# A graph layer on one core: 24 dense batches and 259 gathered groups in place of 25 and 253

**Profile.** One profiled execution on the slowest core, in us unless ns is written; L12 is line 12 of the kernel. 1 busy time (PEld: TensorE's weight loads), 2 busy tenths in 40 slices (PEclk: granted clock), 3 DMA queues, 4 the chain that ended last, 5 costly groups with the idle time before them and its releaser, 6 DMA issues.

```text
span 1477.7 us, 29054 instructions
## 1 busy us (share of the span) xinstructions
PE 1432.3 (97%) x10079; PEld 1182.0 (80%) x10079; DVE 1082.5 (73%) x3644; ACT 560.1 (38%) x1099; POOL 1001.9 (68%) x1065
## 2 busy tenths in 40 slices
PE   7968999999999999999999999999999999999997
PEld 3447888888878888888888788888888888888874
DVE  5777877788777878778788777787766677767742
ACT  4764443443333434334344334333333233323310
POOL 2247777777767777767777767677777777777770
PEclk7987999999999999999999999999999999999998
DMA  7562223222322253223132222342222222222220
GB/s 253 186 190 81 71 71 90 70 87 69 87 72 67 69 185 87 69 86 87 50 86 75 67 83 69 97 144 56 56 67 63 62 62 62 62 69 61 61 63 27
DMA packets 95630, 126.32 MB, mean 85 GB/s; under 512 B 21136, under 2 KB 72839, under 8 KB 95485
## 3 DMA queue, kind: packets, MB, share of 16 engines
q0 software_dynamic: 32384, 66.39, 17.2%
q1 hardware_dynamic: 62222, 57.05, 12.0%
q10 hardware_dynamic: 878, 1.02, 0.2%
HBM read 98.69 MB, written 25.68 MB: 84 GB/s over the span
## 4 chain that ended last, share of the span: by engine, by line
PE 90%; DVE 6%; issue 1%; DMA 1%; ACT 1%; DVEq 0%; POOL 0%; SPq 0%; ACTq 0%; POOLq 0%
PE ps L684 39%; PE ps L668 24%; PE ps L654 13%; PE ps L703 6%; PE ps L701 3%; PE ps L591 1%; DVE arena L1059 1%; PE ps L700 1%; DVE lhot L1061 1%; DVE acc L1125 1%; PE ps L691 1%; DMA own_hT<-work 0%; PE ps L589 0%; DVE work L1150 0%; ACT arena L829 0%
## 5 line engine op out<-in xcount | busy, mean ns | idle before, releaser
L531 POOL DMA_INDIRECT rows<-message_table,idx x1012 | 978.4, 967 | 381.5 <-issue 266.3
L829 ACT CAST arena<-ps 128x500 f16<-128x500 f32 x900 | 468.9, 582 | 788.4 <-PE ps L668 785.6
L684 PE MATMUL ps<-mem,arena 128*120 128x384 bf16 x3675 | 674.0, 329 | 2.4 <-DVE mem L1155 2.4
L1059 DVE TENSOR_SCALAR arena<-iota_j,jkey 128x400 bf16<-128x400 f16 (+2 forms) x1800 | 492.1, 333 | 109.6 <-PE ps L668 109.0
L684 PEld LDWEIGHTS ps<-mem,arena 128*120 128x120 f16 x3675 | 481.3, 135 | 94.6 <-issue 4.2
L668 PE MATMUL ps<-arena,lhot 128*128 128x200 bf16 (+2 forms) x3600 | 439.9, 274 | 18.4 <-ACT arena L829 10.5
L668 PEld LDWEIGHTS ps<-arena,lhot 128*128 128x128 bf16 x3600 | 351.4, 106 | 71.4 <-ACT arena L829 21.5
L1061 DVE TENSOR_TENSOR lhot<-ps,lkey 128x512 bf16<-128x512 f32 x448 | 303.2, 677 | 0.0
L1125 DVE TENSOR_TENSOR acc<-ps,acc 128x20 f32 (+1 forms) x703 | 133.8, 190 | 229.9 <-PE ps L654 141.6
L654 PEld LDWEIGHTS ps<-onehot,rows 128*128 128x128 f32 x2024 | 255.6, 194 | 10.6 <-issue 6.4
L654 PE MATMUL ps<-onehot,rows 128*128 128x27 f32 x2024 | 249.8, 264 | 5.8 <-DVE acc L1125 5.8
(11 more groups left out here) (107 smaller groups left out, 338.7 us busy)
## 6 DMA issues: line engine op xcount, KB each, us to landing
rows<-message_table,idx POOLq DMA_INDIRECT x1012
message_table<-work SPq DMA_DIRECT2D x49, 192.0 KB, 2.0
work<-message_table SPq DMA_DIRECT2D x21, 448.0 KB, 4.3
kept_planes<-work SPq DMA_DIRECT2D x14, 672.0 KB
mem<-kept_planes SPq DMA_DIRECT2D x14, 672.0 KB, 5.7
own_hT<-work SPq DMA_DIRECT2D x49, 64.0 KB, 1.7
work<-own_hT SPq DMA_DIRECT2D x49, 64.0 KB
xr<-in_x_dram SPq DMA_DIRECT2D x48, 64.0 KB, 2.1
```

The costliest lines, as they stand in the source:

```text
L531: pool.indirect_dma_start(out=rows[:, g % SLOTS, u, :], out_offset=None, in_=table_rows, in_offset=bass.IndirectOffsetOnAxis(ap=idx[:, g, ...
L684: m = pe.matmul(psQ[q % 2][0:BG * WG, 0:3 * D], counts[q % 2][:, c * MC + e, :], planes[:, c * MC + e, :, :].rearrange("p v d -> p (v d)") ...
L829: act.copy(counts[q % 2][:, half * HH:(half + 1) * HH, k * WG:(k + 1) * WG], psB[m % 3][:, 0:HH * WG].rearrange("p (h w) -> p h w", w=WG)) ...
L1059: dve.tensor_scalar(jhot[:, i % HOTS, JAT[u]:JAT[u] + HB * w], iota_j[w][:, :], float(t * HB * w), jkey[:, g, u:u + 1], ALU.add, ALU.is_equal)
```

**Timings so far.**

| | before |
|---|---|
| measured, median of 3 | 1482.64 us |
| the profiled execution's own time | 1480.01 us |
| its span in the profile | 1477.7 us |
| TensorE matmul busy | 1432.3 us (97%) |
| TensorE weight load busy | 1182.0 us (80%) |
| VectorE busy | 1082.5 us (73%) |
| GpSimd busy | 1001.9 us (68%) |
| ScalarE busy | 560.1 us (38%) |
| TensorE's share of the chain that ended last | 90% |

**Task.**

```python
h = maximum(layernorm(x), 0)
for t in range(3):                                 # edge types
    msg = relu(h[src] @ W_e[t].T + b_e[t])
    msg = where(edge_type == t, msg, 0)
    parts[t] = segment_sum(msg, dst, 6250)
agg = concat([relu(h), parts[0], parts[1], parts[2]], axis=1)
for t in range(3):                                 # node types
    updated = where(node_type == t, agg @ W_n[t].T + b_n[t], updated)
out = x + updated + h
```

**Patch.** One batch fewer, and one block of edge rows with both kinds.

`BATCHES` goes from 25 to 24, so ND falls from 150 to 144 and NS, the number of gathered groups, rises from 253 to 259. In the prologue the edges lie in four blocks of up to 128 rows, one group to a row. Before, blocks 0 and 1 held the gathered groups and 2 and 3 the dense ones. Now 259 gathered groups need three blocks: block 2 holds MS = 3 gathered groups, followed by the first XD = 18 dense ones, and block 3 the other 126. The blocks that are prepared for gathering are thus three (`SB_ = 3`), and two transposition turns are added (one for indices, one for keys). The functions that take the turned blocks get the place of their part in a block (`S_AT`, `D_AT`).

```diff
-BATCHES = 25
+BATCHES = 24
...
-    SB_ = 2
-    FIRST = (0, P, GD, GD + P)
-    COUNT = (P, GD - P, P, ND - P)
+    SB_ = 3
+    MS = GD - 2 * P
+    XD = -(-(ND - P) // BG) * BG
+    FIRST = (0, P, 2 * P, 2 * P + MS + XD)
+    COUNT = (P, P, MS + XD, ND - XD)
+    S_AT = ((0, P), (0, P), (0, MS))
+    D_AT = ((MS, XD), (0, ND - XD))
...
-        SETS = "AAAAAADDDADADDA"
-        IDX, LOW, KEY, PAIR, OK, TYP = 4, 6, 7, 9, 13, 14
-        TURN_AT = (22, 24, 26, 28, 30, 32, 34, 36, 41, 42, 44, 45, 46)
+        SETS = "AAAAAAADDDDADADDA"
+        IDX, LOW, KEY, PAIR, OK, TYP = 4, 7, 8, 11, 15, 16
+        TURN_AT = (22, 24, 26, 28, 30, 31, 32, 34, 36, 41, 42, 43, 44, 45, 46)
...
-            pool.memset(e_src[:, 1:GB:2, :], 0).then_inc(pads, 1)
+            pool.memset(e_src[:, 2:GB, :], 0).then_inc(pads, 1)
...
             def take(m):
...
-                b, to = (m - IDX, idx) if m < LOW else ((m - PAIR) // 2, jkey)
-                n = COUNT[b] if m < LOW else COUNT[SB_ + b]
-                act.copy(to[:, b * P:b * P + n, :].rearrange("p g u -> p u g"),
-                         psE[m % 2][:, :].rearrange("p (u g) -> p u g", u=TPG)[:, :, 0:n]).then_inc(turn_a, 1)
+                if m < LOW:
+                    (a, n), to = S_AT[m - IDX], idx[:, (m - IDX) * P:(m - IDX) * P + S_AT[m - IDX][1], :]
+                else:
+                    b = (m - PAIR) // 2
+                    (a, n), to = D_AT[b], jkey[:, b * XD:b * XD + D_AT[b][1], :]
+                act.copy(to.rearrange("p g u -> p u g"),
+                         psE[m % 2][:, :].rearrange("p (u g) -> p u g", u=TPG)[:, :, a:a + n]).then_inc(turn_a, 1)
...
             sp_b = slice(0, SB_)
-            de_b = slice(SB_, GB)
+            de_b = slice(2, GB)
...
             def take_key(b):
-                dve.tensor_copy(*taken(KEY + b, key[:, FIRST[b]:FIRST[b] + COUNT[b], :], COUNT[b])).then_inc(turn_d, 1)
+                dve.tensor_copy(*taken(KEY + b, key[:, b * P:b * P + S_AT[b][1], :], S_AT[b])).then_inc(turn_d, 1)
...
             dve.tensor_tensor(own, own, ident[:, :].unsqueeze(1).to_broadcast([P, T, D]), ALU.add)
+            take_key(2)
             relu(SHARED + 8)
```

More of the change, by code:

```diff
@@ L62, in build @@
     EW = GB * GE
-    SB_ = 2
-    FIRST = (0, P, GD, GD + P)
-    COUNT = (P, GD - P, P, ND - P)
+    SB_ = 3
[5 more added lines that the diff above has]
+    D_AT = ((MS, XD), (0, ND - XD))
     assert D == P and NR and ER and GF == G - 1 and GB == 4 and NB == MC * 7 and NB < HB
     assert 5 * EW <= T * NA and SLOTS >= GB and OFF[-1] + WS == WG and BG * WG <= 128 and T * HB * WS < 2048
-    assert SLOPE * G * 1.0 <= N and P < GD <= 2 * P and P < ND <= 2 * P
+    assert SLOPE * G * 1.0 <= N and 0 < MS < P and 0 < XD < P and MS + XD <= P and ND - XD <= P
     table = nc.dram_tensor("message_table", [NB * P, TD], F32, kind="Internal").ap()
@@ L500, in _ @@
             pool.memset(xb[:, NF * D:NB * D], 0.0).then_inc(xpad, 1)
-            pool.memset(e_src[:, 1:GB:2, :], 0).then_inc(pads, 1)
-            pool.memset(e_typ[:, 1:GB:2, :], PAD_TYPE).then_inc(pads, 1)
-            pool.memset(e_dst[:, 1:GB:2, :], FAR).then_inc(pads, 1)
+            pool.memset(e_src[:, 2:GB, :], 0).then_inc(pads, 1)
+            pool.memset(e_typ[:, 2:GB, :], PAD_TYPE).then_inc(pads, 1)
+            pool.memset(e_dst[:, 2:GB, :], FAR).then_inc(pads, 1)
             for b in (0, 2):
-                pool.iota(bound[:, b:b + 2], [[P, 2]], base=FIRST[b], channel_multiplier=1,
+                pool.iota(bound[:, b:b + 2], [[FIRST[b + 1] - FIRST[b], 2]], base=FIRST[b], channel_multiplier=1,
                           allow_small_or_imprecise_dtypes=True).then_inc(consts, 1)
@@ L1062, in dense_hot, with taken @@
                                   lkey[:, g, :].unsqueeze(2).to_broadcast([P, TPG, P]), ALU.is_equal).then_inc(dhot_ok, 1)
-            def taken(m, to, n):
+            def taken(m, to, at):
                 dve.wait_ge(turn_t, m + 1)
-                return to.rearrange("p g u -> p u g"), psE[m % 2][:, :].rearrange("p (u g) -> p u g", u=TPG)[:, :, 0:n]
+                a, n = at
+                return to.rearrange("p g u -> p u g"), psE[m % 2][:, :].rearrange("p (u g) -> p u g", u=TPG)[:, :, a:a + n]
             def take_low():
@@ L1071, in take_low @@
                 dve.tensor_scalar(col_s[:, 0:GD], got[0:1, 0:GD], float(LEFT), None, ALU.add)
-                dve.tensor_scalar(col_d[:, :, 0:BG], got[0:1, 2 * P:2 * P + ND].rearrange("p (b k) -> p b k", k=BG),
-                                  float(LEFT), None, ALU.add).then_inc(turn_d, 1)
+                for b, (a, n) in enumerate(D_AT):
+                    m = dve.tensor_scalar(col_d[:, b * XD // BG:(b * XD + n) // BG, 0:BG],
+                                          got[0:1, (2 + b) * P + a:(2 + b) * P + a + n].rearrange("p (b k) -> p b k", k=BG),
+                                          float(LEFT), None, ALU.add)
+                m.then_inc(turn_d, 1)
             def take_key(b):
-                dve.tensor_copy(*taken(KEY + b, key[:, FIRST[b]:FIRST[b] + COUNT[b], :], COUNT[b])).then_inc(turn_d, 1)
+                dve.tensor_copy(*taken(KEY + b, key[:, b * P:b * P + S_AT[b][1], :], S_AT[b])).then_inc(turn_d, 1)
             def take_low_bits(b):
-                n = COUNT[SB_ + b]
-                to, at = taken(PAIR + 2 * b + 1, lkey[:, b * P:b * P + n, :], n)
+                to, at = taken(PAIR + 2 * b + 1, lkey[:, b * XD:b * XD + D_AT[b][1], :], D_AT[b])
                 dve.tensor_scalar(to, at, 1.0, None, ALU.add).then_inc(turn_d, 1)
```

**Effect.** New time over old: 0.9718, so faster.

The changed kernel takes 1441.24 us, the median of 8 runs (1436.96 to 1445.01), against 1482.57 us for the kernel before in the same sessions (8 runs, 1478.08 to 1486.74). The ratio is 0.9718, with a 95% interval of 0.9699 to 0.9738: 41.3 us less, and 39 to 45 us by the interval. The profiled execution took 1446.61 us, 5 us above its median, where that of before lay 2.6 us under its own. The two traces stand 33 us apart for this reason, and not 41.

A forecast was written before the change was run, and what follows sets the result against it. TensorE set the pace before, GpSimd in much of the middle after. TensorE alone gave 1482.6 - 42 = 1440 us; a span near 1442 us, plus 3 to 5 us and a few for alternating waits, made 1449 us (1439 to 1464).

The forecast's parts named there:

- GpSimd as the pacemaker: Middle of the kernel: GpSimd's gathers, 5.09 us a group, would outlast TensorE's work per gathered step and set the pace.
- TensorE's work per gathered step: Gathered steps: TensorE's work would fall from about 5.2 to 4.9 us a step, under a group's gathers.
- The case against the gain: Gathers and tail: gathers slowed to 1.29 us and a tail kept at 38 us would give about 1480 us.
- A start that was right by luck: First gather: GpSimd would start near 104 us, so 1036 gathers back to back would end near 1424 us.
- TensorE's terms: Removed dense batch: products at 0.183 us and counting matmuls at 0.122 us, 44.6 us together.
- The added groups: Six more gathered groups on TensorE: 24 matmuls of 0.123 us, 3.0 us added.
- TensorE's own sum: TensorE's path over the whole kernel: about 42 us less, which alone would give 1440 us.
- The prologue: Before the gathers: a third block in three VectorE operations and two more turns would add 2 to 3 us.

**Why the prediction was right in its number and wrong in its pacemaker.**

**The main cause.** The time fell by 41.3 us, from 1482.57 to 1441.24 us, because a batch of dense work went from TensorE's path at the cost of six cheap gathered groups. With the batch left out and no groups added, the kernel took 1437.86 us, 44.9 us less than before. The six groups and the larger prologue put 3.4 us of that back, with an uncertainty of several microseconds (the intervals of the two ratios, 0.9699 to 0.9738 and 0.9666 to 0.9738, overlap). The forecast was 1449 us with a range of 1439 to 1464 us, and faster: right, near the lower edge of the range. Errors of size that went against each other, told below, helped the number.

**The step that failed: GpSimd as the pacemaker.** The prediction let TensorE's work per gathered step fall from 5.2 to 4.9 us, under the 5.09 us of a group's four gathers, and added about 9 us to TensorE's own 1440 us for that and for the prologue. The rate of the gathers was right (1036 in 1320.6 us, 5.10 us a group). TensorE's was not: from the first to the last gathered matmul the steps took 1352.2 us for 253 groups before and 1312.6 us for 259 after, 5.34 and 5.07 us a step. With a quarter of the gathers left out, where GpSimd is in nobody's way, TensorE still needed 5.05 us a step, and the kernel took 1440.03 us, 1.2 us less than with all of them and within the noise. So TensorE's work per step was 5.05 us and not 4.9, level with the gathers. Through most of the kernel it stayed the later of the two: the matmuls of a group began 8 to 12 us after its last gather, with the data in place. The prediction gave no working for its 5.2 and 4.9 us. The stretch of the kernel before would have served: 1352.2 us less some 38 us for the batch and plus 5 us for six groups, over 259 steps, is 5.09 us.

**The case against the gain was not met.** The prediction named what would keep the time near 1480 us: gathers of 1.29 us and 38 us behind the last one. The gathers took 1.27 us, and behind the last stood 22.0 us (1422.9 to 1444.8), near the 15 to 20 us of the prediction. With GpSimd close ahead of TensorE, fewer groups are in store when the gathers end.

**A start that was right by luck.** The prediction read from the count of gathers between 100 and 160 us that GpSimd starts near 104 us, and let 1036 gathers end near 1424 us. In the kernel before the first gather stood at 93.5 us. A gather in that stretch was busy for 46.88/44 = 1.07 us, and not for 0.967, so that the count misled. The end at 1422.9 us agrees only because the profiled execution of the changed kernel happened to start its gathers at 102.3 us; with a seventh of the products left out, and the same prologue, they ran from 94.6 to 1413.8 us.

**The sizes of TensorE's terms.** The prediction shared each group's busy time out over its matmuls: 0.183 us a product, 0.122 us a counting matmul, 44.6 us for the batch. The chain of work of the changed kernel shows what a matmul takes of the engine's time when it follows another (start us, us, what):

```profile
712.45 0.81 PE ps L674 x8
713.26 1.14 PE ps L690 x7
714.40 0.81 PE ps L660 x8
715.20 0.81 PE ps L674 x8
716.02 3.41 PE ps L690 x21
```

That is 3.41/21 = 0.162 us a product, 0.81/8 = 0.101 us a counting matmul, and 0.81 us a gathered group. The Trainium skill's page "TensorE: Matmul & The Clock Gate", section "Back-to-back issue gap", has N/2.4 + 2.5 ns for an isolated matmul of N columns at 2.4 GHz, the clock granted in this stretch (1.00), which makes an estimate of 162.5 ns for the 384 columns of a product. The trace agrees. The page adds that in a stream of weight loads and matmuls the spacing falls below that at large N, and this is not seen here, where every product has its own load.

The busy time divided by the count was 13 and 21% above the spacing for products and counting matmuls. The lower clock of some stretches is not the reason: from 240 to 1240 us of the changed kernel the granted clock was 1.00, and the products still had 507.47/2775 = 0.183 us. The timeline shows the reason (start us, us, instruction):

```profile
702.44 1.31 PE L690 MATMUL ps<-mem,arena 128*120 128x384 bf16 x7
703.59 0.97 PE L674 MATMUL ps<-arena,lhot 128*128 128x200 bf16 x8
704.39 0.98 PE L660 MATMUL ps<-onehot,rows 128*128 128x27 f32 x8
```

Seven products are busy for 1.31 us, but the next group starts 1.15 us after their start. The eight counting matmuls are busy for 0.97 us, and the next group starts after 0.80 us. A matmul of one kind overlaps the first one of the next kind, and the busy time of each kind counts that overlap: 1.31/7 = 0.187 and 0.97/8 = 0.121 us.

By spacing, the batch is 147 x 0.162 + 144 x 0.101 = 38 us and not 44.6. TensorE's whole busy time, in which an overlap counts once, says the same: with the batch left out it fell from 1432.3 to 1393.4 us, by 38.9 us. What filled it up to the measured 44.9 us is in part idle time, which fell from 45.4 to 41.4 us (41.5 us in the changed kernel). The clearest part of it are the waits for the copies of the counts, between 160 and 1400 us 7.2 us before, and 2.0 us both with the batch left out and in the changed kernel. This could not be foreseen from what was added up. The remaining 2 us lie within the interval of that run's ratio (0.9666 to 0.9738, 39 to 50 us).

**The added groups were counted half.** The profile of the kernel before lists 2024 gathered matmuls for 253 groups, eight a group and not the four of the program's loop (fp32 operands, recorded as two each). The prediction took 24 for six groups and 3.0 us. It is 48, and 6 x 0.81 = 4.9 us. The two errors, 6 us too much removed and 2 us too little added, went against each other, and 4 us less of idle time covered the rest. That TensorE's own sum, 1440 us, lay so near to the measured time is in part luck.

**The prologue.** It was put at 2 to 3 us. From the first operation on the edge indices to the first gather it takes 50.4, 50.7, 53.0 and 53.5 us in the four traces with the new prologue, and 48.7 and 50.9 us in the two with the old: about 2 us more on average, with a spread of 2 to 3 us in each group. What comes before that operation varies more than the change does. It starts between 44.2 and 49.6 us in three traces with one and the same prologue, and in the profiled executions of the kernels before and after the first gather stood at 93.5 us before and at 102.3 us after. Here VectorE's first operation on the edges, before and, second fence, after:

```profile
44.76 1.23 DVE L996 SCALAR_TENSOR_TENSOR rows<-acc 128x1024 f32<-128x1024 int32 x1 [20.55 <-DMA acc<-in_dst_dram]
```

```profile
48.81 1.76 DVE L1005 SCALAR_TENSOR_TENSOR rows<-acc 128x1536 f32<-128x1536 int32 x1 [22.43 <-DMA acc<-in_dst_dram]
```

Both wait for the edges' DMA. The 4 us between them need not come from the change: it loads the same number of edge rows by as many DMAs of the same sizes, and the spread with one prologue is 5 us. What spreads the start was not tested.

**Why the gain ends here.** With one batch fewer again (23 batches, 265 gathered groups) the kernel took 1471.06 us, 29.8 us more than with 24, near the 6 x 5.1 = 31 us of six more groups of gathers. With a seventh of the products left out of the changed kernel it took 1439.2 us: less work for TensorE is of no more use while the gathers stay. At 24 batches each engine alone needs about 1440 us.

**What to carry to other kernels.**

When work is moved from a bound engine to one with slack, lay both end to end: the start of the second engine plus its operations back to back plus the tail, beside the first engine's new sum. The best split is where they meet, here at 5.1 us a step for both. The step beyond it costs the second engine's full price and is slower although the bound engine has less to do.

An engine that hardly waits need not hold up the others. Look at who waits for it, and how long its output lies in store before it is used. Where two engines are level, only a run with less work on one of them tells.

Take the cost of a pipelined matmul from the spacing in the chain of work, not from busy time over count (13 and 21% too much here), and count the records of one group before multiplying by the program's loop.

**What the runs showed of the hardware that had not been expected.**

Indirect DMAs of 128 rows issued back to back by GpSimd run at a steady pace that nothing here changed: 0.94 us and a gap of 0.30 us each, 1.27 us on average with the longer ones, and 5.09 to 5.11 us a group of four in the three kernels where GpSimd waited least. VectorE was 69 to 73% busy in them, and the DMA engines mostly 20 to 40%. From the end of a group's last gather the landing took 1.6 us in the median, before the change and after it.

A time that rests on neither of two engines alone hardly moves when either is relieved: a quarter of one engine's work (253 gathers, 322 us of it) was worth 1.2 us, and a seventh of the products on the other 2.0 us, both within the noise.
